# State space stage: B and C of all directions from one 128-row product, repeated to eight partitions by DMA

**Profiler page.** The page is one execution under the profiler, slowest core; times in us unless marked ns, Lnnn a source line. Parts: engine busy times, 40 slices in busy tenths (PEclk is TensorE's granted clock), DMA queues, the critical chain, the costliest instruction groups (busy, mean ns, idle before and its releaser), DMA issues. The chain is left out here.

```text
span 2525.0 us, 26930 instructions
## 1 busy us (share of the span) xinstructions
PE 2267.2 (90%) x9570; PEld 994.0 (39%) x9570; DVE 1678.8 (66%) x1275; ACT 1058.8 (42%) x1196; POOL 1286.5 (51%) x552
## 2 busy tenths in 40 slices
PE   7988889977899888998776689999998999999998
PEld 3433233322333223332222145454542555555554
DVE  4699999999998999989999744545545211011111
ACT  3445454544654445555443545444543311111111
POOL 0689999899998999989998200000002200000000
PEclk9998999999999989999899889999997999999999
DMA  3121111122111112211111331333223102010100
GB/s 89 45 49 42 34 43 36 42 51 59 42 34 44 34 42 51 59 42 34 42 34 34 114 77 39 84 75 92 60 66 105 52 13 59 17 50 25 50 25 12
DMA packets 43618, 126.06 MB, mean 50 GB/s; under 512 B 11288, under 2 KB 12248, under 8 KB 43352
## 3 DMA queue, kind: packets, MB, share of 16 engines
q1 hardware_dynamic: 43480, 124.32, 19.9%
HBM read 32.99 MB, written 9.50 MB: 17 GB/s over the span
## 5 line engine op out<-in xcount | busy, mean ns | idle before, releaser
L704 POOL TENSOR_TENSOR hc<-hst,bc 128x1024 f32<-128x1024 f32 x384 | 907.9, 2384 | 112.6 <-DVE hst L641 110.9
L641 DVE TENSOR_TENSOR_SCAN hst<-pda,dbu 128x1024 f32<-128x1024 f32 x384 | 874.3, 2277 | 7.1 <-DVE dbu L632 5.9
L495 ACT ACTIVATE pda<-pda,a_neg 128x1024 f32<-128x1024 f32 x384 | 416.1, 1086 | 434.3 <-PE pda L328 431.1
L632 DVE TENSOR_TENSOR dbu<-pdtu,bc 128x1024 f32<-128x1024 f32 x384 | 461.0, 1201 | 55.0 <-PE pdtu L315 54.5
L328 PE MATMUL pda<-pdt,sel 128*128 128x512 f32 x768 | 295.3, 467 | 106.7 <-DVE hst L641 105.7
L315 PE MATMUL pdtu<-pdu,sel 128*128 128x512 f32 x768 | 312.7, 489 | 59.3 <-DVE dbu L632 56.2
L356 PE MATMUL py<-hc,ssum 128*32 128x256 f32 x3072 | 350.2, 528 | 16.5 <-POOL hc L704 16.0
L1838 DVE SCALAR_TENSOR_TENSOR work<-pA,b,gA 128x1024 f32<-128x1024 f32 x16 | 20.5, 1284 | 459.3 <-PE pB L1698 452.4
L1742 ACT ACTIVATE hid<-ph,b 128x1024 f32<-128x1024 f32 x96 | 106.9, 1113 | 434.2 <-PE ph L1682 434.2
L328 PEld LDWEIGHTS pda<-pdt,sel 128*128 128x128 f32 x768 | 121.4, 199 | 366.7 <-DVE hst L641 265.7
L302 PE MATMUL pz<-xy,wbc 128*128 (+1 forms) x480 | 222.0, 549 | 7.8 <-ACT spR L455 2.6
(11 more groups left out here) (241 smaller groups left out, 2440.5 us busy)
## 6 DMA issues: line engine op xcount, KB each, us to landing
pdt<-tH SPq DMA_DIRECT2D x48, 256.0 KB, 3.6
pdt<-tL SPq DMA_DIRECT2D x48, 256.0 KB, 4.3
pdu<-spW SPq DMA_DIRECT2D x48, 256.0 KB, 4.3
pdu<-spL SPq DMA_DIRECT2D x48, 256.0 KB, 4.5
stack<-hi SPq DMA_DIRECT2D x64, 128.0 KB, 2.4
stack<-lo SPq DMA_DIRECT2D x64, 128.0 KB, 2.4
gA<-gates_scratch SPq DMA_DIRECT2D x16, 512.0 KB, 4.2
udup<-xy SPq DMA_DIRECT2D x24, 256.0 KB, 4.7
```

Of the source, the lines that this page charges most:

```text
L495: nc.scalar.activation(pda[u % 2][:], pda[u % 2][:], ACT.Exp, scale=a_neg[:, g:g + 1]).then_inc(decay_done, 1)
L632: nc.vector.tensor_tensor(dbu[u % 3][:], pdtu[:], bc[:, k, 0, :], ALU.mult).then_inc(dbu_done, 1)
L641: nc.vector.tensor_tensor_scan(o(hst[u % NH_ST]), o(pda[u % 2]), o(dbu[u % 3]), 0.0, ALU.mult, ALU.add).then_inc(scan_done, 1)
L704: nc.gpsimd.tensor_tensor(hc[u % N_HC][:], hst[u % NH_ST][:], bc[:, k, 1, :], ALU.mult).then_inc(hc_done, 1)
```

**Timings so far.**

- time, median of 3: 2519.79 us (2516.14 to 2526.13)
- profiled execution: time, span: 2526.83 us, 2525.0 us
- first and last part of the state space scan: from 78.20 us to about 1390 us of the span
- TensorE matmul (PE) busy: 2267.2 us (90%)
- VectorE (DVE): 1678.8 us (66%)
- GpSimd (POOL): 1286.5 us (51%)
- ScalarE (ACT): 1058.8 us (42%)
- mean granted TensorE clock: 0.962

**Computes.**

```python
x_dbl = jnp.einsum('bkdl,kcd->bkcl', xs, x_proj_weight)
dts, Bs, Cs = (x_dbl[:, :, :R], x_dbl[:, :, R:R + N], x_dbl[:, :, R + N:])   # R = 6, N = 16
dts = jnp.einsum('bkrl,kdr->bkdl', dts, dt_projs_weight)
dt = jax.nn.softplus(dts + dt_projs_bias[None, :, :, None])
def step(h, inp):
    dtt, ut, bt, ct = inp
    dA = jnp.exp(dtt[..., None] * A)
    h = h * dA + (dtt * ut)[..., None] * bt[:, :, None, :]
    y = jnp.einsum('bkdn,bkn->bkd', h, ct)
    return (h, y)
```

**Change tried.** The weights of B and C of all four directions lie side by side as 128 columns, so that one product over an image half gives all 128 rows (16 states x B, C x 4 directions) in `bcn`; ScalarE writes the rows of directions 1 and 3 in column order. Eight transfers an image repeat 16 rows of `bcn` to the 128 partitions of each `bc[:, k, j, :]`. An image has two B/C jobs in place of 16. In the prologue the products are 512 columns wide, have a new order, and wait for fewer of the weight loads; VectorE's norm of images 1 to 3 comes behind the first dt; the transfers of `stack` have a semaphore for each of the two directions and go direction by direction.

```diff
--- before.py
+++ after.py
...
         wr = [sb(f"wr{i}", [n, 4, 32]) for i, (_, n) in enumerate(CT)]
-        wx = [sb(f"wx{i}", [n, K, 2 * NS]) for i, (_, n) in enumerate(CT)]
-        wbc = [sb(f"wbc{i}", [n, K, 2, NS, D8]) for i, (_, n) in enumerate(CT)]
+        wx = [sb(f"wx{i}", [n, 2, K // 2, 2 * NS]) for i, (_, n) in enumerate(CT)]
         wz = sb("wz", [2 * R + 1, 2, NBLK, 2, BLK])
...
         bc = sb("bc", [128, K, 2, L])
+        bcn = sb("bcn", [128, L])
...
-        def bc_jobs(nb, k, *slots):
-            return [(slot, ("bc", nb, k, *divmod(n, 2))) for n, slot in enumerate(slots, 4 - len(slots))]
         def z_jobs(h, first):
             return [(first, ("z", h, 0)), (first + 4, ("z", h, 1))]
         SLOT_JOBS = sorted(
             [job for h in range(2, HALVES + 2) for job in z_jobs(h, (h - 1) * 2 * HU - 7)]
-            + bc_jobs(0, 1, 1, 5, 9, 13) + bc_jobs(0, 3, 17, 21, 31, 35)
-            + [(133, ("dts", 1, 0)), (137, ("dts", 1, 1))]
-            + bc_jobs(1, 0, 145, 149, 159, 163) + bc_jobs(1, 2, 167, 171, 175, 179))
-        FIRST_JOBS = [("dts", 0, 0), ("dts", 0, 1), ("z", 0, 0), ("z", 0, 1)] + [
-            ("bc", 0, k, j, half) for k in (0, 2) for j in range(2) for half in range(2)] + [("z", 1, 0), ("z", 1, 1)]
+            + [(133, ("dts", 1, 0)), (137, ("dts", 1, 1)), (145, ("bc", 1, 0)), (149, ("bc", 1, 1))])
+        FIRST_JOBS = [("dts", 0, 0), ("dts", 0, 1), ("bc", 0, 0), ("z", 0, 0), ("z", 0, 1), ("bc", 0, 1), ("z", 1, 0), ("z", 1, 1)]
         FIRST_BANKS = (pz, py)
         JOBS = len(SLOT_JOBS)
+        K_ORDER = [unit(u)[3] for u in range(0, UNITS, 2 * SG)]
...
             sp.wait_ge(s_ms, 3)
             for i, (c0, n) in enumerate(CT):
-                sp.dma_start(wx[i][:], io["wx"][c0:c0 + n, :, :]).then_inc(s_w, DMA)
                 sp.dma_start(wr[i][:, 0:2, 0:2 * R], io["wr"][c0:c0 + n, :, :]).then_inc(s_w, DMA)
+            for i, (c0, n) in enumerate(CT):
+                for pair in range(2):
+                    sp.dma_start(wx[i][:, pair, :, :], io["wx"].rearrange("c (a p) m -> c p a m", p=2)[c0:c0 + n, pair, :, :]).then_inc(s_w, DMA)
...
-                sp.wait_ge(dt_lo, prep + 1)
-                for ki in range(2):
+                def stack_dt(ki):
                     for part, t in enumerate((tH, tL)):
                         sp.dma_start(pdt[pair][part * BLK:(part + 1) * BLK, ki, :],
-                                     t[ki * BLK:(ki + 1) * BLK, :]).then_inc(pdt_loaded, DMA)
-                sp.wait_ge(dtu_lo, prep + 1)
-                for ki in range(2):
+                                     t[ki * BLK:(ki + 1) * BLK, :]).then_inc(pdt_loaded[ki], DMA)
+                def stack_dtu(ki):
                     for part, t in enumerate((spW, spL)):
                         sp.dma_start(pdu[pair][part * BLK:(part + 1) * BLK, ki, :],
-                                     t[ki * BLK:(ki + 1) * BLK, :]).then_inc(pdu_loaded, DMA)
+                                     t[ki * BLK:(ki + 1) * BLK, :]).then_inc(pdu_loaded[ki], DMA)
+                sp.wait_ge(dt_lo, prep + 1)
+                stack_dt(0)
+                sp.wait_ge(dtu_lo, prep + 1)
+                stack_dtu(0)
+                stack_dt(1)
+                stack_dtu(1)
+            def repeat(b, n, j):
+                k, pair = K_ORDER[n], K_ORDER[n] % 2
+                if b is None:
+                    sp.wait_ge(bc_ready, 2)
+                else:
+                    if (n, j) == (0, 0):
+                        sp.wait_ge(bc_ready, b * 2 + 4)
+                    sp.wait_ge((dbu_done, hc_done)[j], ONE + b * BU + BU - UNITS + (n + 1) * 2 * SG)
+                row = pair * K * NS + k // 2 * 2 * NS + j * NS
+                sp.dma_start(bc[:, k, j, :],
+                             bcn[row:row + NS, :].unsqueeze(1).to_broadcast([NS, D8, L])).then_inc(repeated[j][k], DMA)
             sp.wait_ge(s_xn, 2)
             load_u(0, 0, 0)
+            repeat(None, 0, 0)
             stack(0, 0)
+            repeat(None, 0, 1)
+            for n in range(1, K):
+                for j in range(2):
+                    repeat(None, n, j)
             def body(b, has_next):
                 for h in range(HALVES):
                     if h == HALVES - 1 and not has_next:
                         break
+                    if h == HALVES - 1:
+                        for j in range(2):
+                            repeat(b, 1, j)
...
+                    if h == HALVES - 2 and has_next:
+                        for j in range(2):
+                            repeat(b, 0, j)
+                    elif h == HALVES - 1:
...
+                        for n in range(2, K):
+                            for j in range(2):
+                                repeat(b, n, j)
...
-            pe.wait_ge(s_w, 18 * DMA)
+            pe.wait_ge(s_w, 6 * DMA)
...
-                    _, nb, k, j, _ = job
-                    mm = nc.tensor.matmul(out, wbc[i][:, k, j, :, :], x_cols(i, b + nb, k, 2 * half + q),
+                    mm = nc.tensor.matmul(out, wx[i][:].rearrange("p a k m -> p (a k m)"), x_cols(i, b + job[1], 0, 2 * half + q),
                                           start=(i == 0), stop=(i == 1))
                 if n == len(pieces(job)) - 1:
                     mm.then_inc(z_full, 1)
+            def first_piece(job, bank):
+                kind, half = job[0], job[-1]
+                cols = slice(half * HALF, (half + 1) * HALF)
+                if kind == "z":
+                    if half == 0:
+                        pe.wait_ge(dts_ready, 2)
+                    blk, pair = divmod(job[1], 2)
+                    mm = nc.tensor.matmul(bank[:], wz[:, pair, blk, :, :], dts[pair][:, cols], start=True, stop=True)
+                else:
+                    for i in range(2):
+                        w = wr[i][:].rearrange("p a r -> p (a r)") if kind == "dts" else wx[i][:].rearrange("p a k m -> p (a k m)")
+                        mm = nc.tensor.matmul(bank[:], w, xy[i][:, cols], start=(i == 0), stop=(i == 1))
+                mm.then_inc(z_full, 1)
...
             for at, job in enumerate(FIRST_JOBS):
-                if job[0] == "bc":
-                    pe.wait_ge(s_wbc, 2)
+                if at == 3:
+                    pe.wait_ge(s_wz, 2 * K * DMA)
                 if at >= 2:
                     pe.wait_ge(*z_copied(0, FIRST_JOBS[at - 2]))
-                for n in range(len(pieces(job))):
-                    z_piece(0, job, n, FIRST_BANKS[at % 2])
-                if at == 3:
+                first_piece(job, FIRST_BANKS[at % 2])
+                if at == 4:
                     group_means(1, 1, B - 1)
-                elif at == 4:
+                elif at == 5:
...
-                    _, nb, k, j, half = job
+                    _, nb, half = job
                     if not (isinstance(b, int) and b + nb == 0):
-                        done = b * BU + nb * (BU - UNITS + (k // 2 + 2 * (k % 2) + 1) * 2 * SG)
-                        act.wait_ge(dbu_done, ONE + done)
-                        act.wait_ge(hc_done, ONE + done)
-                    nc.scalar.activation(bc[:, k, j, half * HALF:(half + 1) * HALF], bank[:, :], ACT.Copy).then_inc(bc_ready, 1)
+                        for j in range(2):
+                            for k in range(K):
+                                act.wait_ge(repeated[j][k], (b + nb) * DMA)
+                    cols = slice(half * HALF, (half + 1) * HALF)
+                    nc.scalar.activation(bcn[0:64, cols], bank[0:64, :], ACT.Copy)
+                    nc.scalar.activation(bcn[64:128, :].rearrange("p (w h) -> p h w", h=HH)[:, half * (HH // 2):(half + 1) * (HH // 2), :],
+                                         bank[64:128, :].rearrange("p (h w) -> p h w", w=WW), ACT.Copy).then_inc(bc_ready, 1)
...
             for n, job in enumerate(FIRST_JOBS):
                 z_copy(0, job, n, FIRST_BANKS[n % 2])
-                if n == 3:
+                if n == 4:
                     sp_exponent(0)
                     sp_log(0, True)
+                elif n == 5:
                     deviation(1, 1, B - 1)
                     nc.scalar.preload_act_table_set("natural_log_exp_and_others")
-                elif n == 7:
                     split_dt(0, True)
                     split_dtu(0)
...
+            group_eps(0, 0, 1)
             group_norm(0, 0, 1)
-            dve.wait_ge(s_w, 18 * DMA)
-            for i, (_, n) in enumerate(CT):
-                for k in range(K):
-                    last = nc.vector.tensor_copy(
-                        wbc[i][:, k, :, :, :].rearrange("p a n j -> p (a n) j"),
-                        wx[i][:, k, :].unsqueeze(2).to_broadcast([n, 2 * NS, D8]))
-                last.then_inc(s_wbc, 1)
...
-                    dve.wait_ge(bc_ready, b * 16 + 4 * (u // (2 * SG) + 1))
+                    dve.wait_ge(repeated[0][k], (b + 1) * DMA)
...
             first_log1p_rest()
+            group_eps(1, 1, B - 1)
+            first_dt()
```

(52 more changed lines are left out.)

**After the run.** The kernel now needs 1.3% less time.

| | before | after |
|---|---|---|
| time, median | 2519.78 us (4 runs) | 2489.68 us (2485.32 to 2493.47, 4 runs) |
| ratio | | 0.9868, 95% interval 0.9840 to 0.9896 |
| profiled execution: time | 2526.83 us | 2490.64 us |
| first `dbu` product | 78.20 us | 56.44 us |
| first scan, end of last scan | 81.89, 1400.76 us | 60.12, 1364.48 us |

The change is 30 us faster (1.2% by the medians, 1.3% by the ratio). The profiled executions are 36.2 us apart: the one of before was 7 us above its median, the one of after 1 us. All of it lies in the state space stage; what follows the last scan takes the same 1124 us.

A forecast was written before the change was run, and what follows sets the result against it. VectorE was taken as the limit inside the state space stage. 25 us (prologue) plus 28 (image starts) less 2 (lower clock) gave 51 us, from 2519.8 to 2469 us, range 2450 to 2488.

The forecast's parts named there:

- Prologue: Before the scan: one half product instead of eight stays in the stretch before the first scan product, taking 25 us off.
- The chain: Prologue: statistics end at 33.1 us, half product and variances about 41, subtraction 47.5, transfer 52, broadcast 53.
- Images' starts: Main loop: 14 of 16 B/C products an image go; of some 9 us stall at each of four starts, 7 return: 28 us.
- the main loop after the images' starts: Only a 2 us deduction, since a less busy TensorE may be granted a lower clock more often.
- ScalarE is not the limit: Main loop: claimed of ScalarE beside the repeats, which have units of slack before use; no size given.
- the strongest way to a slower end: Repeats hold up stacking transfers or slow GpSimd by 0.2 us a unit, costing 77 us, about 2546; slower: chance 0.03.

**Why the prediction was right in direction and 21 us too high in its gain.**

The forecast was a gain of 51 us to 2469; measured was 30 us, to 2489.7, 1.7 us above the top of its range. Both traces together say where the 36.2 us between the profiled executions come from: 21.8 us in the prologue, 28.8 us at the images' starts, and 14.5 us given back at units 72 to 87 of three images; the rest of the kernel is the same to within half a microsecond.

**The main cause of the measured gain** is in two parts. The scan loop starts 21.8 us earlier (first product 56.44 instead of 78.20 us): between the dt of the first units and their broadcast TensorE made eight half products of B and C of 4.67 us each, and now makes one of 4.08 us, as the other of the two that are left comes before the dt. This is read from the two traces; no run tests it alone, or tells it from the new order of the prologue. And the strided and plain B/C pieces that made TensorE's broadcast late at the start of each image are gone: VectorE's stall in units 0 to 23 fell from 36.7 to 7.9 us over the four images.

**Prologue, forecast 25 us, measured 21.8: right, 3 us high.** The chain was the one named: statistics of images 1 to 3, means, a half product, variances, two products, the split, GpSimd's subtraction, the transfer, the broadcast. It was mis-sized at its ends. The statistics ended at 35.2 us, not 33.1: the images' loads are issued 1.3 us later (16.57 instead of 15.24 us), behind two more weight transfers, and how fast they land varies, as with the same loads the statistics ended anywhere from 31.7 to 35.6 us in six traces. And from the end of GpSimd's subtraction (50.07 us) to the broadcast (55.22 us) went 5.2 us for a transfer put at 4.5.

**Images' starts, forecast 28 us, measured 28.8: right in size, and its mechanism half tested.** With the kernel before reading the image in plain order for directions 1 and 3, and nothing else changed, a pair of matmuls for 256 columns took 0.59 to 0.70 us instead of 1.02 to 1.11, the stalls there fell from 36.7 to 17.5 us, and the kernel took 2511.0 us instead of 2523.9. So some two thirds of the gain at these places is the strided reading. The smaller part is put down to the number of products, which no run varied by itself. The Trainium skill, page "SBUF — State Buffer", section "Door 1: The DMA port swizzle", says that accesses which leave a 16-byte line pay a penalty; the reading here steps by 128 bytes, and the measured 1.11 against 0.70 us agrees with it.

**The step that failed: the main loop after the images' starts.** The forecast took 2 us off, for a lower clock more often. Measured were 14.5 us of new stalls at units 72 to 87 (4.9, 5.9 and 3.7; in a second trace 4.1, 3.1 and 5.9) where the kernel before had none. Two things come together there, a hand-off and half clock, and the forecast had the second alone and too small. The hand-off: a B/C half is one product over 128 rows, and ScalarE must copy it in two instructions, 0.59 and 1.04 us, where it was one of 0.60; the next product stands right behind it on the same bank, and TensorE, in order, stands idle for 1.1 to 1.5 us with VectorE's broadcast queued behind. The forecast counted ScalarE's time in total ("ScalarE is not the limit", true: 42% busy) and not who waits for its copy. The clock: 24.5 of the 27.6 us of stall in the two traces are in units whose mean granted clock was below 0.95, and at half clock the broadcast takes 1.22 us instead of 0.73.

**Neither alone made such stalls.** With the hand-off as it is and the clock at 1.00 ahead of it and through it, it cost VectorE 0 to 0.6 us. With the repeats of images 1 to 3 left out the clock was 1.00 over these units in two images, and VectorE was busy for 28.00 of 28 us. With the two products moved to later slots that are followed by free ones, an image had 8 us there at a clock of 0.57 and VectorE lost nothing; the stalls of these units shrank to 0.9 us in all. With one copy of 0.6 us in place of the two the stalls were gone in all three images and the kernel took 2479.1 us instead of about 2490 (4.6 us of it in that trace by an earlier start of the scan, 3.5 of which the edit doesn't explain); but the clock was 0.98 or more there, so this run does not say which of the two it cured. More than half of the stalls, 15.8 of 27.6 us, come behind the hand-offs, all but about 2 us of it at half clock, among the products of the next dt. That the hand-offs had used up the lead that these needed fits all runs, but is argued and not shown.

**Why the clock fell just there stays open.** The lower level is 1.2 GHz, the higher 2.4. All six windows of units 72 to 80 in the changed kernel's two traces had a clock of 0.71 to 0.84, and VectorE lost 1.8 to 4.6 us in each; those of the runs with one copy and without repeats had nearly no slow stretch, though their loops had as much half clock in all, 142 and 144 us against 146. It may be that TensorE's wait lets the clock go, but without repeats it waited as well (0.74 and 0.97 us) and the clock stayed; or it is chance. The Trainium skill, page "TensorE: Matmul & The Clock Gate", section "What's actually happening", says that "the default state is throttled, and activity releases the throttle". With dummy products in the loop's free slots the loop's time at half clock fell from 146 to 110 us, which agrees, but the kernel took 2491.7 us: no time came back, and stalls grew at other places (units 0 to 23 from 7.9 to 12 us).

**The repeats, named as the strongest way to a slower end, cost nothing measurable here.** Without those of images 1 to 3 the kernel took 2484.8 us (2480.4 to 2497.6), ratio 0.9860 against 0.9868; a cost of a few us is not excluded. GpSimd's product stayed at 2385 ns. But they land in 9.8 us, not in 4.2, and they stand in one order with the load of u: when the B/C products came 9 to 11 units later, that load was held behind them, GpSimd waited 20 to 21 us for it at each image's end, and the kernel took 2543.2 us. The mechanism was real; the place of the products keeps 12 us of slack from it.

**The measure.** The two profiled executions are 36.2 us apart, the medians 30.1. The rows were read from an execution 7 us above the median of its kernel, and the forecast was subtracted from the median: 6 us of the 21 are the choice of the execution.

In sum: 51 forecast; less 3 in the prologue, less 11 in the loop (28.8 and 0.3 gained, 14.5 lost, so 14.6 instead of 26), less 6 for the reading of one execution, is 31, and 30 was measured.

**What to carry to other kernels.**

When a product is made wider so that fewer are needed, look at who copies it out of PSUM and what stands behind the copy: an in-order engine that waits 1 us for a bank takes 1 us of slack from the next thing that the bottleneck needs, however idle both engines are on average, and a stretch at a lower clock may then find none left. A removed piece of work is worth what it cost at its own place: here a strided read made a piece 1.6 to 1.7 times as dear as the same piece in plain order. And before moving a job later in a schedule, follow the transfers that wait for it in program order, as an unrelated load behind them moves as well.

**What the hardware showed that I had not expected.**

- A transfer that reads 16 partitions and writes each row eight times (512 KB, inside SBUF) landed in 9.8 us in the median, where a 512 KB load from HBM took 4.3.
- A pair of matmuls over 256 columns took 1.02 to 1.11 us with a step of 32 elements between the columns read, against 0.59 to 0.70 in plain order, at the same full clock.
- A matmul job of the prologue with 512 columns took 4.08 us where two of 256 took 4.67: four weight loads of the eight are saved, the columns are not.
- The same program's two traces had loop time at half clock of 146 and 164 us, at partly different places, and total times of 2490.64 and 2494.91 us.
- Half clock by itself need not cost the bottleneck: 8 us at a clock of 0.57 took nothing from VectorE where no hand-off stood ahead, and 16 us at 0.51 right behind one took 2.8 us.
